# Subject numbers read from DRAM into registers, and ten warm-up matmuls instead of fourteen

### What does this kernel compute?

```python
# layer 0
x = x + (einsum('bnh,boh->bno', x, weight[subject_id]) + bias[subject_id][:, None, :])
# layer 1: causal_ema is a decaying running sum along the rows
ctx   = causal_ema(x, tau_ctx)
wg    = sigmoid(concat([x, ctx], -1) @ Wg.T + bg)
gated = x * wg
h1    = gelu(x @ Wn1.T + bn1)
mod   = 0.5 + sigmoid(h1 @ Wn2.T + bn2)            # 2 values per row
traces = [causal_ema(gated * mod[..., d:d+1], tau_raws[d]) for d in range(2)]
temporal = sum(traces[d] * softmax(blend, 0)[d] for d in range(2))
gate  = sigmoid(temporal @ Wtemp.T + btemp)
soma  = gelu(x @ Wsoma.T + bsoma)
x = x + layernorm((soma * gate) @ Wout.T) * gamma + beta
```

### What does the change do?

SyncE no longer transfers the subject numbers to SBUF. It reads each one into a register from the DRAM tensor itself. The transfer, its buffer, its semaphore and the wait for it are gone, so the load of x's first slice is now the first thing that the queue issues. The places of the two register reads in the order of the queue are as before. The number of warm-up matmuls is 10 instead of 14. (Semaphores are also declared in a line that names one less.)

```diff
-WARM_UPS = 14
+WARM_UPS = 10
...
-        idt = sb("idt", [1, BATCH], mybir.dt.int32)
...
-        ids_in, small_in, bsubj_in, affine_in = (sem(f"{n}_in") for n in ("ids", "small", "bsubj", "affine"))
+        small_in, bsubj_in, affine_in = (sem(f"{n}_in") for n in ("small", "bsubj", "affine"))
...
         @block.sync
         def _(sp):
-            sp.dma_start(idt[:], ids).then_inc(ids_in, 16)
 
             def load_x0(c):
                 sp.dma_start(xraw[:, c], x_t[0, :, c]).then_inc(x0_in[c], 16)
 
             load_x0(0)
-            sp.wait_ge(ids_in, 16)
-            sid = [sp.value_load(idt[0:1, 0:1], min_val=0, max_val=w_subj.shape[0] - 1)]
+            sid = [sp.value_load(ids[0:1, 0:1], min_val=0, max_val=w_subj.shape[0] - 1)]
...
             load_weight(AT_N1)
-            sid.append(sp.value_load(idt[0:1, 1:2], min_val=0, max_val=w_subj.shape[0] - 1))
+            sid.append(sp.value_load(ids[0:1, 1:2], min_val=0, max_val=w_subj.shape[0] - 1))
```

### What does the profiler show before the change?

One profiled execution on the slowest core, in us unless ns is written; L12 is line 12 of the kernel. 1 busy time (PEld: TensorE's weight loads), 2 busy tenths in 40 slices (PEclk: granted clock), 3 DMA queues, 4 the chain that ended last, 5 costly groups with the idle time before them and its releaser, 6 DMA issues.

```text
span 570.1 us, 7060 instructions
## 1 busy us (share of the span) xinstructions
PE 557.2 (98%) x2452; PEld 460.2 (81%) x2452; DVE 488.0 (86%) x744; ACT 209.2 (37%) x346; POOL 80.8 (14%) x104
## 2 busy tenths in 40 slices
PE   8999999999999999999999999999999999999984
PEld 8888888888888888888888888888888888888763
DVE  4899999898978979799897997969889698886966
ACT  5972543214523154331633226232452224521130
POOL 0000023000420005200051000600015000330004
PEclk9999999999999999999999999999999999999998
DMA  8743120421022400333003130032200310013101
GB/s 244 259 134 86 37 75 5 145 50 62 0 77 72 110 0 0 111 111 112 0 1 111 38 110 1 8 114 42 95 0 37 111 37 0 0 73 76 39 0 74
DMA packets 29948, 37.82 MB, mean 66 GB/s; under 512 B 3031, under 2 KB 19415, under 8 KB 29031
## 3 DMA queue, kind: packets, MB, share of 16 engines
q1 hardware_dynamic: 29490, 37.53, 21.9%
q10 hardware_dynamic: 436, 0.01, 0.0%
HBM read 20.73 MB, written 8.42 MB: 51 GB/s over the span
## 4 chain that ended last, share of the span: by engine, by line
PE 74%; DVE 17%; ACT 4%; issue 2%; DMA 1%; POOL 1%; SPq 0%; DVEq 0%; POOLq 0%; ACTq 0%
PE psA L308 12%; PE psA L310 12%; PE psA L309 12%; PE psB L310 9%; PE psB L309 9%; PE psB L308 9%; PE psA L435 4%; PE psA L432 4%; PE psA L431 4%; DVE tr L885 3%; DVE tr L831 2%; DVE tr L751 2%; DVE cts L754 2%; DVE th L751 1%; DVE wg L754 1%
## 5 line engine op out<-in xcount | busy, mean ns | idle before, releaser
L719 POOL TENSOR_TENSOR res<-res,beta_b 128x512 f32<-128x512 f32 x32 | 56.3, 1792 | 436.8 <-DVE xs_sgs L754 436.8
L885 DVE TENSOR_TENSOR_SCAN tr<-decay,tr_last,tr 128x512 f32<-128x512 f32 x64 | 78.5, 1267 | 0.0
L598 ACT ACTIVATE th<-psA,half_b 128x512 f32<-128x512 f32 x28 | 19.3, 690 | 103.3 <-PE psA L310 103.3
L754 DVE TENSOR_TENSOR cts<-tr,cts 128x512 fp32r<-128x512 f32 x64 | 50.7, 793 | 5.8 <-ACT cts L575 5.8
L831 DVE TENSOR_TENSOR_SCAN tr<-decay,ctx_last,y 128x512 f32<-128x512 f32 x32 | 53.4, 1710 | 0.0
L308 PE MATMUL psA<-cts,wtemp 128*128 128x512 f32 x128 | 50.0, 391 | 2.7 <-DVE cts L754 2.7
L575 ACT ACTIVATE cts<-tr 128x512 fp32r<-128x512 f32 x32 | 20.3, 634 | 83.4 <-DVE tr L892 83.2
L431 PE MATMUL psA<-wout,xs_sgs 128*128 128x512 f32 x128 | 50.0, 391 | 0.2 <-ACT xs_sgs L618 0.2
L308 PE MATMUL psA<-ys,wg 128*128 128x512 f32 x128 | 49.9, 390 | 0.1
L309 PE MATMUL psA<-cts,wtemp 128*128 128x512 f32 x128 | 49.8, 389 | 0.0
L309 PE MATMUL psA<-ys,wg 128*128 128x512 f32 x128 | 49.8, 389 | 0.0
(11 more groups left out here) (147 smaller groups left out, 1156.7 us busy)
## 6 DMA issues: line engine op xcount, KB each, us to landing
res<-normed SPq DMA_DIRECT2D x64, 128.0 KB, 2.7
out<-res SPq DMA_DIRECT2D x32, 256.0 KB, 2.0
xraw<-in_x_t SPq DMA_DIRECT2D x7, 1024.0 KB, 5.1
mod<-mod_rows SPq DMA_DIRECT2D x8, 512.0 KB, 3.7
xraw<-in_x_t SPq DMA_DIRECT2D x4, 256.0 KB, 5.0
res<-in_w_subj SPq DMA_DIRECT2D x4, 256.0 KB, 5.1
res<-in_w_g SPq DMA_DIRECT2D x4, 256.0 KB, 3.8
res<-in_w_temp SPq DMA_DIRECT2D x4, 256.0 KB, 2.7
```

Of the source, the lines that this page charges most:

```text
L719: pool.tensor_tensor(res[:, j], res[:, j], beta_b[:], ALU.add).then_inc(res_beta, 1)
L754: return dve.tensor_tensor(dst, a, bits(hi), ALU.subtract)
L885: dve.tensor_tensor_scan(buf, decay[:, 1 + d:2 + d].to_broadcast([P, N]), buf, tr_last[:, d, c:c + 1], ALU.mult, ALU.add).then_inc(trace, 1)
```

### What were the times without the change?

| | |
|---|---|
| median of 3 runs | 572.8 us (572.22 to 572.99) |
| time of the profiled execution | 572.07 us |
| its span | 570.1 us |
| TensorE matmul busy | 557.2 us (98%) |
| VectorE busy | 488.0 us (86%) |
| ScalarE busy | 209.2 us (37%) |
| granted TensorE clock, 1.54 to 45 us | 1.00 |
| DMA engines' busy share, 3 to 4 us | 0.74 |
| DMA engines' busy share, 5 to 6 us | 0.95 |

### What was expected?

It took TensorE as the limit, busy 557.2 of 570.1 us. An earlier start worth 0.16 us plus 0.2 us from the loads made about 0.35 us less: 572.4 us, range 571.5 to 573.3.

### Faster or slower?

| | kernel before | kernel after |
|---|---|---|
| median | 572.63 us (572.22 to 573.46, 10 runs) | 574.08 us (573.47 to 574.57, 10 runs) |
| profiled execution | 572.07 us, span 570.1 us | 573.62 us, span 571.5 us |

The account below looks back on a forecast made before the run.

Parts of the forecast that it names:

- the estimate of this read: SyncE queue, first register read from DRAM: 0.47 to 1.66 us, middle 1.07, so weights issued at 2.1 to 3.3 us.
- the gain of 0.2 us: SyncE queue: first weight slice issued at 2.7 us (middle) instead of 2.93, 0.2 us earlier than before.
- the prediction's own sum: Start of the kernel: 0.16 us of earlier TensorE start plus 0.2 us from earlier loads, about 0.35 us less.
- 0.16 us of room: TensorE at the fourth weight slice: split at 15.24 us, taken up at 15.40, so only 0.16 us of earlier start survives.
- The way from the issue to the end: First 16 us: the end moves only if TensorE's first real matmuls and what feeds the next ones move together.
- the second read is absorbed: SyncE queue near 7 us: the same longer read comes again, ahead of loads that have some room.
- The gain from fewer warm-ups: TensorE: four warm-ups fewer, 1.73 us, ending at 5.85 instead of 7.58 us; first real matmul can start 0.5 us earlier.
- the way to the slower side: First real matmuls: clock falls to half after a 1 us gap, some 2 us longer, 574.6 us; slower by over 0.2%: 0.09.

### Why was the prediction wrong?

The prediction gave 572.4 us and 0.82 to a change of less than 0.2%. The kernel took 574.08 us against 572.63, ratio 1.0023 (1.0013 to 1.0032).

**The main cause is the first register read from DRAM.** It holds the SyncE queue for 2.31 us in two loads (pointer 1.70 us, number 0.61 us), where the read from SBUF took 0.47 us. In the kernel before, the transfer, the wait for it and the SBUF read together had ended at 2.43 us; now the read alone ends at 3.53 us. So the first weights are issued at 4.04 us instead of 2.93. With both reads from DRAM and the fourteen warm-ups kept, the kernel took 573.47 us against 572.41: 1.06 us of the loss. With the second read alone from DRAM and fourteen warm-ups it took 572.57 us, so the cost lies in the first. And a kernel that never reads DRAM into a register, but repeats the SBUF read until the weights go out at 4.06 us, took 573.92 us with ten warm-ups, ratio 1.0023, as the change does, and its fastest run (573.26 us) is above all 33 of the kernel before. The delay from that issue on is what costs.

**The step that failed** is the estimate of this read. The prediction put it between 0.47 us and 0.47 + 1.19 = 1.66 us, the upper end being the transfer and the SBUF read together, and from that the issue between 2.1 and 3.3 us. It took for granted that a register read from DRAM can't be slower than the way over SBUF. Measured were 2.31 us and 4.04 us, because the read is two loads in a row; the load of the pointer alone (1.70 us) took more than the estimate's upper end for everything. With the measured delay of 1.11 us in place of the gain of 0.2 us, the prediction's own sum (0.16 us of room, then one for one) gives about 0.95 us more, which is near 573.75 us and outside its range; this is an estimate from its own terms. The Trainium skill, on the page "Runtime: NRT & Kernel Launch" in the section "The ~15µs preamble/postamble breakdown", gives about 1.3 us for the preamble's `TENSOR_LOAD`, register loads from HBM. No load in the traces of this case is at that figure: seven pointers took 1.04 to 1.98 us, and seven numbers 0.47 to 0.94 us.

**The way from the issue to the end was read rightly.** The prediction said that TensorE takes the fourth slice of weights up only when VectorE has split it, with 0.16 us of room, and that only what the loads gain or lose passes through. The split came at 16.05 us instead of 14.55 and TensorE followed at 16.79 instead of 15.40; the span grew by 1.4 us. The queue's 1.11 us became 1.50 us at the split; the second slice also took longer to land (4.88 us against 4.38).

**That the second read is absorbed was right.** The prediction gave the loads behind it some room. It was also slower, 1.13 + 0.85 us against 0.29 us from SBUF, and with it alone from DRAM and fourteen warm-ups the kernel took 572.57 us against 572.41, ratio 1.0000.

**The gain from fewer warm-ups had to be small, and none was seen.** The prediction took 1.73 us off at the mean price of a warm-up; their end moved by 1.42 us, from 7.58 to 6.16 us, and what follows waits for weights. With ten warm-ups alone the median was 572.42 us against 572.44, and the faster six of eleven runs (572.25 us) are no better than the faster 18 of the 33 runs of the kernel before (572.26 us).

**The clock was named as the way to the slower side and given too little weight.** The prediction priced a fall to half clock in the first real matmuls at 2 us, and held that the clock had been full before. It had been full only just: the warm-up rows stood 0.213 us apart until about 7.1 us, then 0.112, so in the profiled kernel before only the last of the fourteen warm-ups ran at full rate. With ten warm-ups alone five of eleven executions took 573.43 to 574.52 us, and the profiled one of them had its first matmuls 0.43 us apart instead of 0.23. There the warm-ups had ended before the clock rose. In three other profiled executions with ten warm-ups it had risen during them, TensorE then stood idle for 2.3 to 2.4 us, and the matmuls behind fell to half rate. With fourteen no profiled execution had this.

The mean granted clock that is recorded for each run says the same: with fourteen warm-ups it is 0.995 to 0.997 in all 76 runs of the experiments, and with ten it is 0.993 or 0.994 in 23 of 54 runs, each of 573.8 us or more. The Trainium skill says on the page "TensorE: Matmul & The Clock Gate", in the section "What's actually happening", that the lower clock is the default and that activity releases it. The traces agree: all eight begin their warm-ups at the slow pace, six of them pass to the fast one during the warm-ups, between 4.5 and 7.1 us, and where the clock was low after the idle time, it was back to 0.98 and 1.00 while the matmuls ran on.

**The two costs do not add up.** TensorE's start on the next matrix shows it, one profiled execution each. The span ends 551.5 to 551.8 us after this start in every one:

| profiled execution | next matrix starts, us | span, us |
|---|---|---|
| before | 18.46 | 570.1 |
| second read from DRAM, fourteen warm-ups (weights landed late) | 19.10 | 570.9 |
| both reads from DRAM, fourteen warm-ups | 19.88 | 571.4 |
| after: late weights, full rate | 19.96 | 571.5 |
| ten warm-ups alone, half rate | 20.06 | 571.8 |
| ten warm-ups, SBUF read three times: late weights, half rate | 20.39 | 572.1 |
| ten warm-ups, first read from DRAM: late weights, half rate | 20.45 | 572.2 |
| ten warm-ups, second read from DRAM, half rate (weights landed late) | 20.82 | 572.6 |

Late weights cost 1.50 us here, half rate 1.60 us, both together 1.99 us. At full rate TensorE waits for the late weights (0.51 us for the fourth slice in the kernel after). At half rate it is late itself: with the first read from DRAM the split of the fourth slice ended at 16.73 us, and TensorE took it up at 17.50 us without a wait. That fits the kernel after, whose fastest runs are at 573.47 and 573.52 us, like the kernel with fourteen warm-ups and DRAM reads, and whose upper six are 0.5 to 1.1 us above these. The one profiled execution of the kernel after (573.62 us) ran its real matmuls at full rate, so half rate was not seen there row by row. But four of the upper six have a mean clock of 0.993 or 0.994, and the four fastest have 0.995 or 0.996. How much of the 1.3 us is the clock's stays open: the interval of the reads alone, 0.5 to 1.5 us, allows anything from nothing to about 0.8 us.

### What carries over to other kernels?

A register read from DRAM in front of a load is not a saved transfer: it is a pointer load and a value load in a row, 2.3 us here on a queue where transfer, wait and SBUF read had ended after 1.7 us (0.75 to 2.43 us). Look for what leaves a queue behind such a read, and count from that issue to the first wait that has no room. Warm-up matmuls should here have reached up to the first real one, and their own spacing tells whether the clock has risen, which the clock's column did not. Before they are cut, compare their end with the time at which the first operands land in the executions where they land late, and time the kernel often enough to see a second group of times, as a median alone (572.42 against 572.44 us) can hide it.

### What was not expected of the hardware?

- Loads of one register differed widely. From DRAM, the first pointer load of an execution took 1.66 to 1.98 us, also when it came at 7 us, and a second one 1.04 or 1.13 us; the numbers behind them took 0.47 to 0.94 us. From SBUF, the first read took 0.46 or 0.47 us and each later one 0.27 to 0.29 us.
- The length of the gap alone does not decide on the clock. After 1.07 us of idle time the matmuls ran at half rate (ten warm-ups alone), after 1.63 us at full rate (the kernel after), and after 1.46 us at full rate as well (fourteen warm-ups, second read from DRAM). In the first two the warm-ups had ended at the slow pace, row for row alike; what made the difference is open.
- The clock rose at different times in the same warm-ups: at 4.5, 4.7, 5.2, 5.5, 6.7 and 7.1 us in six executions, and in the two others not before they ended near 6.2 us. Where it rose and TensorE then stood idle for 2.31 to 2.38 us, it fell (three executions); where the idle time was 0.52 or 1.46 us, it did not (two). These few executions are no proof of a rule.
- The same weights, issued at 2.93 or 2.94 us, let ScalarE's first split begin at 6.15 us in one execution, at 6.53 us in a second, and at 7.38 and 7.52 us in two others.
